# Experts' lists spaced 17 KB apart, second batch's moments in two places, GpSimd's first low part behind the first media rows

**Trace summary.** The page is one execution under the profiler, slowest core; times in us unless marked ns, Lnnn a source line. Parts: engine busy times, 40 slices in busy tenths (PEclk is TensorE's granted clock), DMA queues, the critical chain, the costliest instruction groups (busy, mean ns, idle before and its releaser), DMA issues. The chain is left out here.

```text
span 1497.3 us, 29981 instructions
## 1 busy us (share of the span) xinstructions
PE 1464.5 (98%) x10138; PEld 1345.8 (90%) x10138; DVE 1223.7 (82%) x3169; ACT 942.0 (63%) x2047; POOL 580.1 (39%) x650
## 2 busy tenths in 40 slices
PE   8999999999999999999999999999999999999997
PEld 6888888888888888888988888988899999999996
DVE  7879989898898989989898998787767766666685
ACT  5665655656556555655656556556668877777775
POOL 4323324242332424324243333333444555445542
PEclk9999999999999999999999999999999999999998
DMA  6210101101110110101101010032556555555563
GB/s 200 57 36 15 43 22 41 53 16 43 23 36 22 51 43 15 44 22 46 48 16 44 23 36 22 8 98 70 111 153 195 157 132 134 145 145 128 132 184 76
DMA packets 83491, 107.99 MB, mean 72 GB/s; under 512 B 24297, under 2 KB 68390, under 8 KB 83086
## 3 DMA queue, kind: packets, MB, share of 16 engines
q1 hardware_dynamic: 67374, 87.03, 18.2%
q0 software_dynamic: 15824, 18.98, 7.9%
q10 hardware_dynamic: 144, 0.05, 0.0%
HBM read 87.68 MB, written 18.35 MB: 71 GB/s over the span
## 5 line engine op out<-in xcount | busy, mean ns | idle before, releaser
L973 POOL TENSOR_SCALAR probs<-probs,rsum 128x512 f32<-128x512 f32 x256 | 182.4, 724 | 636.2 <-DVE rsum L1696 630.1
L1197 ACT ACTIVATE pt_hi<-turn 128x512 fp32r<-128x512 f32 x256 | 139.0, 595 | 228.3 <-PE turn L1356 226.8
L999 POOL DMA_INDIRECT out_rows<-yo,token x71 | 127.6, 1797 | 188.5 <-DVE yo L1872 168.6
L1821 DVE TENSOR_TENSOR ht_lo<-hs,ht_hi 128x512 fp32r<-128x512 f32 x142 | 98.3, 692 | 116.1 <-ACT ht_hi L1164 112.9
L1096 ACT ACTIVATE probs<-score,nbias 128x512 f32<-128x512 f32 x256 | 172.8, 684 | 1.9 <-DVE nbias L1692 1.8
L1155 ACT ACTIVATE hs<-ph,vecs 128x256 f32<-128x256 f32 (+1 forms) x284 | 114.2, 457 | 94.5 <-PE ph L199 84.1
L1948 DVE TENSOR_TENSOR pt_lo<-turn,pt_hi 128x512 fp32r<-128x512 f32 x256 | 164.0, 682 | 3.9 <-ACT pt_hi L1197 3.5
L1690 DVE TENSOR_REDUCE smax<-score 128x1 f32<-128x512 f32 x256 | 164.0, 679 | 2.9 <-PE score L199 2.7
L197 PE MATMUL py<-w_hi,ht_lo 128*128 (+1 forms) x568 | 162.8, 287 | 3.2 <-DVE ht_lo L1821 1.7
L198 PE MATMUL py<-w_lo,ht_hi 128*128 (+1 forms) x568 | 161.0, 284 | 0.6 <-issue 0.5
L199 PE MATMUL py<-w_hi,ht_hi 128*128 (+1 forms) x568 | 160.8, 283 | 0.0
(11 more groups left out here) (251 smaller groups left out, 4746.5 us busy)
## 6 DMA issues: line engine op xcount, KB each, us to landing
w_raw<-in_L_ffn_W SPq DMA_DIRECT2D x45, 1024.0 KB, 5.4
spread<-mean_and_factor SPq DMA_DIRECT2D x15, 512.0 KB
xhat_rows<-rows SPq DMA_DIRECT2D x16, 264.0 KB, 2.2
x_raw<-in_x SPq DMA_DIRECT2D x16, 256.0 KB, 3.0
c_raw<-in_ctx SPq DMA_DIRECT2D x16, 256.0 KB, 3.2
out_rows<-x SPq DMA_DIRECT2D x16, 256.0 KB
z_turned<-in_x_turned SPq DMA_DIRECT2D x15, 256.0 KB, 3.8
z_turned<-in_ctx_turned SPq DMA_DIRECT2D x15, 256.0 KB, 4.5
```

The lines of the kernel that those rows point to most:

```text
L973: last = pool.tensor_scalar(probs[n % 2][:, t, :], probs[n % 2][:, t, :], rsum[:, n % 2, t:t + 1], 1.0, ALU.mult, ALU.mult)
L999: pool.indirect_dma_start(out=A["out"], out_offset=bass.IndirectOffsetOnAxis(ap=token[:, u:u + 1].bitcast(U32), axis=0), in_=yo_of(t)[:, s ...
L1197: act.activation(pt[0][:, 2 * t:2 * t + 2, :], turn[t][:, :].rearrange("p (j i) -> p j i", j=2), ACT.Copy).then_inc(s_pthi, 1)
L1821: dve.tensor_tensor(lo[:, :], hs[n % N_HS][:, :], hi[:, :].bitcast(F32), ALU.subtract).then_inc(s_hlo, 1)
```

**Timings so far.**

| what | value |
|---|---|
| time, median of 3 runs (lowest to highest) | 1505.71 us (1504.64 to 1506.18) |
| profiled execution: its own time, its span | 1498.99 us, 1497.3 us |
| busy: PE, DVE, ACT, POOL | 1464.5, 1223.7, 942.0, 580.1 us |
| PE busy from 0 to 20 us, 20 to 40, 40 to 60 | 14.98, 18.56, 19.31 us |
| granted PE clock from 0 to 100 us, of full speed | 1.00 |
| POOL, low part of v1 (`wkv_lo<-v_raw`) | starts at 25.80, takes 2.55 us |
| POOL, low part of k1 (`wkv_lo<-k_raw`) | 16.52, 3.51 us |
| DVE, scaling of the maxima (`nbias<-smax`), steps 0 and 1 | 18.88, 1.17 us; 29.16, 0.17 us |
| PE, first product that uses GpSimd's first low part | 10.80 us |
| indirect writes into `expert_lists`, issue to landing | 2.1 / 2.2 / 5.5 us (min, median, max) |

**Reference program.**

```python
# attention: 8 heads of 128; keys and values come from the context AND from the normalised x
xn = layernorm(ctx, gamma_media, beta_media)
ln = layernorm(layernorm(x), gamma_lat, beta_lat)
q = ln @ Wq + bq
k, v = split(concatenate([xn, ln], axis=1) @ Wkv + bkv)      # 512 keys per batch
x = x + tanh(g_xattn) * (softmax(q k^T / sqrt(128)) v @ Wo + bo)
# mixture of experts: 8 experts, the best 2 of each token
xhat = layernorm(x)
weights, indices = top_k(xhat @ Wg + bg, 2); weights = softmax(weights)
x = x + tanh(g_ffn) * sum_over_2(weights * (silu(xhat @ W1[e] + b1) @ W2[e] + b2))
```

**Patch.** The lists of the experts begin 34 tiles of 512 bytes apart instead of 32. The first `prepare_a(1)` is split in two and moved up in step 0: the x rows behind the low part of the second head's keys, the context rows ahead of the low part of the last value unit. GpSimd waits for the first batch's normalised context rows (`s_z`) before its first weight subtraction. One `warm_up` has 5 transposes instead of 8.

```diff
-LIST_TILES = TOKENS // P
+LIST_TILES = TOKENS // P + 2
 LISTS = E * LIST_TILES + LATE_SUB
...
-WARM_UP = 20, 3, 8, 6
+WARM_UP = 20, 3, 5, 6
...
                 pool.tensor_tensor(rs_a[:, cols], ve["a"][:, cols], minus_half[:, cols], ALU.pow).then_inc(s_rs0, 1)
+
+            pool.wait_ge(s_z, 1)
             lo_weights(pool, "pool", "q0", "k0", "k1")
...
                     if u[0] == "k":
+                        if i == 0:
+                            prepare_a(1, 0)
                         if i in (2, 3):
                             centre(1, i - 2)
...
                 for u in steps[i]:
+                    if i == 0 and u == [v for v in steps[0] if v[0] == "v"][-1]:
+                        prepare_a(1, 1)
...
                 if i == 0:
                     lo_weights(dve, "dve", "q1")
-                    prepare_a(1)
```

**After the run.** The kernel needs nearly the same time, 0.49% less.

| | before | after |
|---|---|---|
| median of 6 runs (lowest to highest) | 1505.18 us (1503.71 to 1506.78) | 1497.63 us (1496.51 to 1499.76) |
| ratio, 95% interval | | 0.9951, 0.9938 to 0.9964 |
| profiled execution, its time and span | 1498.99 us, 1497.3 us | 1497.76 us, 1496.0 us |

The kernel became 7.5 us faster, more than the range allowed. But the two profiled executions differ by only 1.3 us of span: the profiled execution before is 4.7 us shorter than the shortest of the six timed ones, while the one after lies among its own. The span therefore does not show the gain.

The account below looks back on a forecast made before the run. TensorE, busy for 98% of the span, was taken to set the time. From 1505.7 us, 0.8 us for the start and 0.8 us for the moments were subtracted, with 0 for the spacing: 1504.1 us, range 1501.9 to 1506.2.

Parts of the forecast that it names:

- the lists' spacing: Lists' indirect writes: only addresses change, writes land in 2.2 us (median) off TensorE's path; counted as 0.
- GpSimd's first low part: Start: moved behind the normalised media rows, it stops holding up VectorE's context rows, read as 0.95 us; 0.8 us counted.
- The first key product: Start, on TensorE: follows the context rows, expected to end near 7.9, and the transposes; 0.8 us counted for this piece.
- The moments of the second batch: VectorE, 26.00 to 27.9: their halves fill pauses of 1.23 and 1.00 us, moving the maxima up by nearly 1.9 us.
- the scaling of the maxima: Small scaling behind the second head's maxima: meets GpSimd's 2.55 us low part and waits for its end.
- TensorE's wait: End of the second head's maxima chain: of a 1.15 us wait, 0.8 us counted as gain.
- The strongest counter-case: Moments miss the pauses and hold TensorE 1.9 us, nothing won at the start: 1507.6 us; no separate chance given.

**Why the prediction was wrong.**

**The step that failed: the lists' spacing was counted as 0.** The prediction said that it changes addresses only, and that the indirect writes land in 2.2 us off TensorE's path. On a chip where the kernel before took 1501.5 us, the spacing alone made it 1497.7 us (ratio 0.9974, 0.9963 to 0.9985), the three edits at the start alone 1499.5 us (0.9988, 0.9979 to 0.9997). Together that is 0.9962, or 5.7 us of 1505.2; the measured 7.5 us (0.9951, 0.9938 to 0.9964) agree within the intervals. By the medians the spacing is the larger part, though the two intervals overlap on this chip. On a chip where the kernel before took 1530.8 us they do not: the spacing alone took off 21 us (0.9859, 0.9827 to 0.9891), the edits at the start alone 7.6 us (0.9945, 0.9921 to 0.9968). Why the start was worth more there than 2 us is open, and the whole change took off no more on another such chip (0.9892, 0.9834 to 0.9949) than the spacing alone.

**What the spacing takes away** are, where the kernel is slowest, pauses of 3 to 5 us in the attention, in the microseconds behind the lists' writes. Profiled on the chip of 1531 us, the kernel before had five of over 3 us; TensorE waited 26.9 us from 60 to 1045 us. With the spacing alone it waited 13.8 us, with one pause over 3 us. The profile before, on which the prediction rests, has 8.8 us there, with no pause over 1.3 us. The pauses also cost time after their end: behind each of the five the granted clock was 0.50 to 0.53 in a stretch of 2 or 3 us, and behind the one of 4.59 us eight transposes took 1.91 us instead of 1.03.

On chips of about 1500 us the profiles show less. From the first to the last write into the lists the profile before has 880.4 us, the start alone 881.9, the spacing alone 878.8 and the whole change 878.8. That is 1.6 to 3.1 us of the 3.8 that the spacing gave in the timed runs. No execution of the kernel before that took its usual time on such a chip was profiled, so that the rest is pauses too is argued and not shown.

**That it is the spacing itself**, and not what it moves: with 16 spare rows behind the lists, which move the next tensor by the same 8 KB and leave the lists 16 KB apart, the ratio was 0.9976 (0.9944 to 1.0008), on a chip where the kernel before took 1531.6 us. By the interval, what it moves is worth 0.56% at most, where the spacing took 1.41%. This was not repeated on a chip of about 1500 us.

**What is not shown** is how addresses 16 KB apart hold up the engines. The writes land no sooner with the spacing (median 2.4 us against 2.3). In one pause VectorE waited 6.53 us for factors from DRAM, and a load that comes late behind the writes would explain that one. In another TensorE stood 4.59 us with its operands ready and nothing releasing it, and ScalarE 8.01 us. A late load, of data or of instructions, does not show there: from 204 to 218 us no DMA queue moved a packet. Nor is it shown that the addresses matter and not the number of writes. Putting the writes of ten batches side by side in one row each, as many as before, left no pause over 1.3 us in two profiles (ratios 0.9972 and 0.9985), but on chips that had few, and the batch behind the first writes still took 0.5 and 1.0 us more than later ones.

The Trainium skill says in "Runtime: NRT & Kernel Launch", section "Instruction fetch mechanics", that a sequencer loads its instructions in blocks of 16 KiB over a DMA queue of its own while it executes, at a cost that is mostly hidden. The profile before agrees on the blocks (86 loads, 1.41 MB); whether the TensorE pause is one that was not hidden, no run here shows.

**What hid it was in front of the reader.** The profiled execution took 1498.99 us, and the timed runs 1504.64 to 1506.18. The prediction subtracted its gains from the median but looked for them only in the trace, which lacks the 5.7 to 7.2 us that each of these runs took on top. The two profiles differ by only 1.3 us of span for the same reason, and because the last addition to the output started 2.35 us behind its data in the one after and 0.42 us in the one before.

**The start came much as forecast.** GpSimd's first low part, a subtraction on q's weights, had held VectorE: with that part behind them, the context rows fell from 1.68 to 0.74 us. The Trainium skill's "Advanced Engine Details and Errata", section "GPSIMD Details", has GpSimd share a read and a write interface with VectorE, which fits this. The first key product started 1.07 us earlier (12.72 to 11.65), or 0.88 without the 0.19 us by which the x rows, which the change does not touch, already came earlier; 0.8 was counted. This gain is not there in every execution: in the one profiled with the spacing alone on the chip of 1531 us, q's weights arrived later, GpSimd's part started at 7.89 us instead of 7.07, and the rows took 0.73 us in the old order too. The moments of the second batch filled both pauses of VectorE, the scaling of the maxima then waited for GpSimd's next low part (1.04 us) as expected, and TensorE's wait fell from 1.15 to 0.20 us, by 0.95 where 0.8 was counted. In sum it is 2.04 us, or 1.85 without the 0.19, instead of 1.6, and 2.0 us in the timed runs of the start alone on the chip of 1501.5 us. The strongest counter-case, moments that miss the pauses, did not come.

**What to carry to other kernels.**

Compare the profiled execution with the timed runs before anything is summed: where they are microseconds apart, the trace lacks what is paid in the others, and an edit that the trace prices at zero may act just there. An edit of DRAM addresses under scattered small writes should be priced as open, with a range that reaches to the timed runs' gap, and tested alone. A pause of TensorE has to be priced with the slow matmuls behind it, not by its length alone.

**What the runs showed of the hardware that was not expected.**

- The same kernel took 1499 to 1507 us on some chips and 1519 to 1540 us on others, and from execution to execution it varied by up to 19 us on the latter. With the lists 17 KB apart the runs lay 1.4 us apart on a chip of 1501 us, and 7.2 us apart on one of 1531.
- Writes of 4 bytes into eight lists 16 KB apart, which no engine of the attention waits for, are followed by pauses of TensorE, ScalarE or VectorE; in the profile on the chip of 1531 us the latest of five began 16.5 us behind the end of the last write. With 17 KB they were fewer and shorter (one of 3.6 us), not gone.
- Behind each of the five pauses of 3 to 5 us the granted clock of TensorE was 0.50 to 0.53 in a stretch of 2 or 3 us; TensorE's busy time rose by 12.3 us over the span for the same 10138 matmuls.
